# The first loads of an adaptive-norm mixture-of-experts kernel: x on another queue, parameters moved, conditions held 64 wide and read with a broadcast stationary operand

### What is the reference?

```python
# x (2, 512, 128), cond (2, 64), all float32
dg, db, ug, ub = (cond @ m for m in (down_gamma, down_beta, up_gamma, up_beta))
w_down = down_project[None] * dg[:, None] + db[:, None]     # (2, 128, 32)
w_up = up_project[None] * ug[:, None] + ub[:, None]         # (2, 32, 128), ...
x2 = relu(x @ w_down) @ w_up + x
flat = x2.reshape(1024, 128)
probs = softmax(flat @ gate_W.T)                            # 8 experts
top_v, top_i = top_k(probs, 2)
routed = sum over the two experts of top_v * (silu(flat @ w1_e) * (flat @ w3_e)) @ w2_e
shared = mean over 8 shared experts of the same form        # 64 wide each
out = x + 0.5 * shared + 0.5 * routed
```

### Which lines change?

x is issued first on ScalarE's queue, where `pr` was; `pr` is issued on SyncE's queue behind `md`, where x was. Each condition stands 64 times in `md` instead of 128 times. The matmuls of L690 take one column of it, repeated 128 times by its access pattern, as their stationary operand; the matmul of L692 takes the 128 columns of the two conditions together.

```diff
 @block.sync
     sp.dma_start(md[:], mods).then_inc(mods_in, 16)
-    sp.dma_start(xT, x_cols).then_inc(x_in, 16)
+    sp.dma_start(pr[:], params).then_inc(params_in, 16)
     sp.dma_start(ws13_raw[:], ws13).then_inc(ws13_in, 16)
...
 @block.scalar
-    act.dma_start(pr[:], params).then_inc(params_in, 16)
+    act.dma_start(xT, x_cols).then_inc(x_in, 16)
     act.wait_ge(inner_done, 1)
...
 @block.tensor
     pe.wait_ge(mods_in, 16)
     for b in range(B):
-        i = mm(gu[:, 2 + b, 0:P], md[:, AT_COND + P * b:AT_COND + P * b + P], md[:, 0:P], start=True, stop=True)
+        at = AT_COND + P // B * b
+        cond = md[:, at:at + 1].to_broadcast([C, P])
+        i = mm(gu[:, 2 + b, 0:P], cond, md[:, 0:P], start=True, stop=True)
     i.then_inc(mods_done, 1)
-    mm(px[:, 1, 0:2 * D], md[:, AT_COND + P // 2:AT_COND + P // 2 + P], md[:, 2 * H:MODS],
+    mm(px[:, 1, 0:2 * D], md[:, AT_COND:AT_COND + P], md[:, 2 * H:MODS],
        start=True, stop=True).then_inc(mods_done, 1)
...
-mods = np.concatenate([gammas] + [np.broadcast_to(cond[b][:, None], (cond.shape[1], 128)) for b in range(B)], axis=1)
+mods = np.concatenate([gammas] + [np.broadcast_to(cond[b][:, None], (cond.shape[1], 128 // B)) for b in range(B)], axis=1)
```

### Where does the old version spend its time?

How to read it: one execution, slowest core, us unless ns; L and a number is a source line. 1 busy time by engine, 2 the same in 40 slices (tenths; PEclk the granted TensorE clock), 3 DMA queues, 4 the chain that set the end, 5 groups by cost and what they waited for, 6 DMA issues and landing times.

```text
span 101.9 us, 2158 instructions
## 1 busy us (share of the span) xinstructions
PE 93.2 (91%) x747; PEld 83.8 (82%) x747; DVE 55.9 (55%) x143; ACT 53.6 (53%) x100; POOL 61.3 (60%) x84
## 2 busy tenths in 40 slices
PE   6999999998898899999999999999999999999800
PEld 2635778695588799999999999999999999999700
DVE  0047889999507778988757667553331133302390
ACT  5025699703678585576757484848386663210000
POOL 6998600005777787787778787877777772360000
PEclk9999999999999999999999999999999999999999
DMA  2999999983522123811110212233331111003822
GB/s 65 290 423 431 418 431 415 333 291 134 58 65 53 41 53 54 334 56 52 32 52 28 51 42 50 44 52 52 52 59 51 51 51 35 26 27 100 334 105 103
DMA packets 4460, 13.75 MB, mean 135 GB/s; under 512 B 1073, under 2 KB 1202, under 8 KB 3682
## 3 DMA queue, kind: packets, MB, share of 16 engines
q1 hardware_dynamic: 2514, 9.86, 25.7%
q0 software_dynamic: 1504, 3.13, 13.2%
q10 hardware_dynamic: 432, 0.62, 1.8%
HBM read 11.04 MB, written 2.57 MB: 134 GB/s over the span
## 4 chain that ended last, share of the span: by engine, by line
PE 68%; DVE 15%; DMA 9%; issue 3%; POOL 1%; ACT 1%; POOLq 0%; DVEq 0%
PE py L856 18%; PE gu L838 13%; PE gu L827 8%; PE gu L828 8%; PE gu L829 8%; DMA xg<-table,src_idx 3%; DMA late<-y_rows 3%; DVE base L669 3%; PE px L808 3%; PE gu L684 3%; DMA y_rows<-late,dst_idx 2%; PE gu L680 2%; DVE hot_slot L573 1%; PE gu L690 1%; PE py L703 1%
## 5 line engine op out<-in xcount | busy, mean ns | idle before, releaser
L320 POOL DMA_INDIRECT xg<-table,src_idx x23 | 25.4, 1105 | 18.5 <-DVE src_idx L588 11.8
L328 POOL DMA_INDIRECT y_rows<-late,dst_idx x23 | 25.3, 1101 | 9.9 <-issue 5.8
L629 DVE TENSOR_TENSOR h<-silu,gu 128x512 f32<-128x512 f32 x23 | 15.6, 686 | 22.6 <-PE gu L838 13.9
L856 PE MATMUL py<-w_raw,h 128*128 x184 | 23.1, 276 | 0.0
L856 PEld LDWEIGHTS py<-w_raw,h 128*128 128x128 f32 x184 | 21.7, 192 | 0.2 <-issue 0.2
L827 PE MATMUL gu<-xh,w_hi 128*128 128x256 f32 x64 | 18.7, 293 | 0.5 <-issue 0.4
L829 PE MATMUL gu<-xh,w_lo 128*128 128x256 f32 x64 | 18.1, 283 | 0.0
L828 PE MATMUL gu<-xl,w_hi 128*128 128x256 f32 x64 | 18.1, 283 | 0.0
L412 ACT ACTIVATE silu<-gu 128x512 f32<-128x512 f32 x23 | 13.7, 595 | 6.4 <-PE gu L829 3.2
L419 ACT ACTIVATE late<-py,slot_gate 128x128 f32<-128x128 f32 x23 | 8.4, 367 | 12.6 <-PE py L856 11.3
L838 PE MATMUL gu<-xs,wide 128*128 128x128 f32 x112 | 13.9, 278 | 0.7 <-ACT xs L408 0.7
(11 more groups left out here) (142 smaller groups left out, 117.8 us busy)
## 6 DMA issues: line engine op xcount, KB each, us to landing
w_raw<-in_w SPq DMA_DIRECT2D x6, 1024.0 KB, 9.9
table<-xr SPq DMA_DIRECT2D x2, 264.0 KB
wide<-in_x_cols SPq DMA_DIRECT2D x1, 512.0 KB, 4.2
ws_raw<-in_ws SPq DMA_DIRECT2D x1, 512.0 KB, 4.9
base<-in_x_rows SPq DMA_DIRECT2D x1, 512.0 KB, 3.9
late<-y_rows SPq DMA_DIRECT2D x2, 256.0 KB, 3.7
late<-y_rows ACTq DMA_DIRECT2D x2, 256.0 KB, 4.0
out<-base SPq DMA_DIRECT2D x2, 256.0 KB, 2.0
```

The source lines that it names most:

```text
L320: nc.gpsimd.indirect_dma_start(out=xg[:, u], out_offset=None, in_=table, in_offset=bass.IndirectOffsetOnAxis(ap=src_idx[:, u:u + 1], axis= ...
L328: nc.gpsimd.indirect_dma_start(out=y_rows, out_offset=bass.IndirectOffsetOnAxis(ap=dst_idx[:, u:u + 1], axis=0), in_=yb[:, u], in_offset=None,
L629: tt(h[:, i % 2, F * half:F * half + F], silu[:, n % 2], gu[:, 2 + n % 2], ALU.mult).then_inc(mix_done, 1)
L856: ins = mm(py[:, m % 2, 0:D], h[:, i % 2, stride * c + P * k:stride * c + P * k + P], w2_raw[:, bass.ds(e, 1), P * c:P * c + P].rearrange( ...
```

### How fast was the old version?

| | |
|---|---|
| time, median of 3 runs | 103.58 us (103.36 to 103.70) |
| the profiled execution's own time | 103.74 us |
| its span in the trace | 101.9 us |
| granted TensorE clock, mean | 0.998 |
| TensorE (PE) busy | 93.2 us, 91% |
| VectorE (DVE) busy | 55.9 us, 55% |
| ScalarE (ACT) busy | 53.6 us, 53% |
| GpSimd (POOL) busy | 61.3 us, 60% |
| DMA | 13.75 MB, mean 135 GB/s |

### What happened to the run time?

Run time went up by 1.2%.

The changed kernel took 105.07 us in the median of 6 runs (103.93 to 106.19), the kernel before 103.58 us (103.36 to 103.94) in 6 runs. The ratio is 1.0115 with a 95% interval of 1.007 to 1.0161, so the change makes the kernel slower by about 1.2%. The ratio leaves out the two longest of the six runs; with them the medians stand 1.49 us apart.

A forecast was written before the change was run, and what follows sets the result against it. The prediction took the early chain through L697, the product of x and w_down, as the bound: only what moves it reaches the end. About -0.12 us for x and +0.10 us for md gave 103.5 us, range 103.0 to 104.1.

The forecast's parts named there:

- The gain from an earlier x: Start of the product of x and w_down (L697): removing the wait for x gains 0.10 to 0.15 us.
- The delay of the modulations: First loads: md lands 0.2 to 0.5 us later beside 512 KB of x; matmuls start 0 to 0.2 us later.
- The slack of 0.35 us: Before the first modulation matmul: md lands at about 3.63 us and is used at 3.98 us.
- The other side: First loads: x holds md back over half a microsecond, w_down and all behind move equally, 104.1 us; chance of slower 0.24.
- The gather that might swallow a tenth: First gather, 3.52 us beside the last weight loads: may swallow a shift of a tenth of a microsecond.
- The parameters behind the modulations: Parameter load behind md: starts some 0.6 us later, yet arrives before VectorE wants it at 5.3 us.
- the likely 4.5 us: Parameter load behind md: the more likely arrival is near 4.5 us.
- the prediction's own worst case of 5.7 us: Parameter load behind md: arrival at about 5.7 us if it takes twice the 2.2 us it took before.

The follow-up runs named there:

- the long execution: The changed kernel run once more with no edit, for a second trace: 106.04 us in one run, span 104.2 us.

### Why was the prediction wrong?

The forecast was 103.5 us, no measurable change, range 103.0 to 104.1; measured were 105.07 us and a ratio of 1.0115 (1.007 to 1.0161). The main cause is that the modulations (the first small load, which starts the chain) land 1.3 to 1.7 us later, because x is fetched beside them from another queue. In long executions TensorE also stays at half rate until past the score matmuls, which adds to it. Swapping the two queues alone, with the plain operand kept, took 105.82 us (ratio 1.0197, 1.0131 to 1.0263); the broadcast operand and the smaller modulations alone took 103.85 us (ratio 0.9995, 0.9959 to 1.0031).

- **The gain from an earlier x, 0.10 to 0.15 us.** This was misread. The row of the product with w_down names x, but x had landed at 1.33 + 4.2 = 5.53 us and the loads began at 5.98 us. By the chain of the profile what held them was TensorE's own matmul ahead, which ran from 5.00 to 6.06 us at half rate. With the smaller modulations and the broadcast operand alone x landed at 5.24 us, and the product still began at 5.99 us. There was no wait for x to take away.
- **The delay of the modulations, estimated at 0.2 to 0.5 us.** This step failed. They took 2.9 us to land before and 4.2 us after, and 4.5 to 4.7 us in four further traces with x beside them. The prediction had the right competitor and gave no working for its size. The 112 KB (144 KB with the plain operand) landed after the 512 KB in all five traces in which both began together, on whichever queue each was. At the 349 to 400 GB/s that moved from 2.8 to 4.2 us in two of these traces 512 KB take 1.3 to 1.5 us, which is about the delay: the modulations come as if they stood behind x. The Trainium skill, "DMA: Bandwidth & Descriptors", section "Queues, rings and completion order", says that each DMA engine goes round its queues packet by packet and drains a whole packet, typically 9 to 17 descriptors, before it switches. As an estimate from that page, if a row of x is one descriptor, x gives each of 16 engines 8 of its 128 rows, all in one packet. The traces fit that, in that x of 512 KB landed 3.7 to 4.2 us after its issue and the modulations 4.2 to 4.7 us; no run here shows the packets themselves, nor why x came first each time.
- **The slack of 0.35 us before the modulations are used.** Read rightly, but far too small for that delay: in the two traces of the changed kernel TensorE idled 0.92 and 1.36 us, and its matmuls on them started 1.00 and 1.44 us later than before.
- **The other side, that x holds the modulations back by more than half a microsecond and the time is 104.1 us.** The right mechanism, priced at 0.5 us over the kernel before, where the median moved by 1.49 us: in the execution of 106.04 us the first router step started 2.28 us late and the span was 2.3 us longer.
- **A term that was missing: the rate of TensorE in the first 14 us.** The prediction took every duration behind the delay as fixed, and took it that only what moves the product with w_down can reach the end. The durations differ by execution. When the clock had risen by the time the modulations came, the four matmuls on them took 0.71 us and the kernel 103.93 us, close to the traced execution before (103.74 us), whose clock rose at least 3.9 us later, while the ten small matmuls from 8.92 us ran. When it had not, they took 1.22 us and the score matmuls 0.66 instead of 0.43 us, which added 0.84 us to the 1.44 us. Twelve more small matmuls on zeros in the gap, with the modulations just as late, gave 104.07 us (ratio 1.0041, 1.0003 to 1.0079). A shorter run of matmuls on zeros in the kernel before, with the modulations on time, gave 104.28 us (1.0043, 1.0001 to 1.0086); in its trace the product with w_down came 0.36 us sooner and the first router step 0.54 us later. In the two traces of the changed kernel the rise came before 4.98 us and after 12.65 us. The Trainium skill, "TensorE: Matmul & The Clock Gate", Part 1, says too that the rise moves between runs of one and the same kernel. It puts the variation of that point at 500 ns either way; here it was over 7 us, and the measurement decides.
- **The early rise is not a gain of the change.** The kernel before spreads as well, and its shortest runs took 102.92 us (of 19) and 102.89 us (of 13). With the modulations late the shortest runs measured beside these were 103.78 us (gap filled, of 10) and 103.71 us (x and the modulations exchanged, of 4), 0.86 and 0.82 us above. Traces of runs of 103.79 and 103.71 us of these two show the early rise. So the late load seems to cost about that much even where the clock rises early. This is an estimate from single runs, and no trace shows that the shortest runs of the kernel before had the early rise.
- **The gather that might swallow a tenth.** It swallowed nothing. In the long execution it took 3.54 us as before (3.52) and passed on 2.3 us; in the short one it took 3.80 us and gave 0.28 us away.
- **The parameters behind the modulations.** They landed by 1.34 + 3.8 = 5.1 us, or 5.5 us in the long execution, ahead of VectorE's first use at 5.80 and 6.75 us, and cost nothing. That is later than the likely 4.5 us, and 5.5 us is behind the 5.3 us at which VectorE wanted them before, as the prediction's own worst case of 5.7 us already was: there they were in time only because the modulations were later still.

What stays open is what makes the clock rise early, and how often it does. TensorE stood idle for 0.92 us ahead of the modulations in the execution of 103.93 us too, and for 1.23 us with x and the modulations exchanged (103.71 us), and the clock had risen all the same. So the gap can at most make a late rise more frequent. Traces exist for two executions of the changed kernel; its other runs between 104.57 and 106.19 us are put down to the same cause only by their times. That filling the gap makes an early rise more frequent is supported by the times alone, 8 of 10 runs under 104.5 us with the gap filled against 3 of 15 without, not shown execution by execution.

### What carries over to other kernels?

A small first load is not safe from a large one on another queue: here it landed 1.3 to 1.8 us later whenever the large one began with it. Send the small tensor that starts the compute chain alone or beside one of its own size, and put the large one behind it even if that queue looks longer. Check how long the first consumer can really wait before moving a load, and do not take the name on a wait for its cause: look when that load landed, and how long the engine's own work ahead ran. Filling the gap on TensorE took back most of the loss here (1.2% to 0.4%), so it is worth a try where a wait cannot be avoided. And compare several executions: one early rise of the clock hid the whole delay in the first trace.

### What did the runs show of the hardware?

- Two transfers issued within 0.01 us of each other, 112 KB and 512 KB, landed after 4.2 to 4.7 us and 3.7 to 4.2 us: the small one last, on SyncE's queue and on ScalarE's. Of 144 KB it took 4.5 us. Beside 96 KB the small one, of 112 or 144 KB, took 2.7 to 2.9 us.
- The issue of 512 KB took 0.38 us and that of 112 KB 0.54 us (0.55 us on ScalarE's queue) as first transfers of a queue, and that of 96 KB 0.38 us; the issue time does not follow the bytes.
- TensorE worked at 1.2 GHz in the first microseconds while the granted clock in the profile's rows was 1.00. That stretch ended before 4.98 us in one execution of the changed kernel and after 12.65 us in another, over 7 us apart.
- At that rate a stationary operand of one column repeated 128 times by its access pattern took as long as a plain one: 1.22 us for the four matmuls in both.
